# A decoder layer on one core: mixer output with tokens on partitions, first loads and first-stage VectorE work in another order

**Trace summary.** One profiled execution on the slowest core, in us unless ns is written; L12 is line 12 of the kernel. 1 busy time (PEld: TensorE's weight loads), 2 busy tenths in 40 slices (PEclk: granted clock), 3 DMA queues, 4 the chain that ended last, 5 costly groups with the idle time before them and its releaser, 6 DMA issues.

```text
span 326.1 us, 5700 instructions
## 1 busy us (share of the span) xinstructions
PE 274.2 (84%) x1600; PEld 219.9 (67%) x1600; DVE 203.7 (62%) x775; ACT 188.7 (58%) x402; POOL 122.7 (38%) x170
## 2 busy tenths in 40 slices
PE   1999999898989999999989989953978959999900
PEld 1986757475567788888977879742766748788700
DVE  1571537285576899989978987997258514444306
ACT  1336556555576878876766777630466636777600
POOL 7249736460201000102710560073027775565620
PEclk9999999999999999999999999995579989999955
DMA  6999999000005230000100010011213133222138
GB/s 185 355 202 195 206 199 175 2 0 2 0 0 193 67 120 12 0 1 10 52 9 0 28 41 3 0 49 42 60 36 72 50 89 99 77 68 55 35 100 286
DMA packets 32701, 25.87 MB, mean 79 GB/s; under 512 B 3149, under 2 KB 29202, under 8 KB 32416
## 3 DMA queue, kind: packets, MB, share of 16 engines
q1 hardware_dynamic: 28256, 20.24, 27.6%
q0 software_dynamic: 2304, 4.24, 3.9%
q10 hardware_dynamic: 2112, 1.05, 1.1%
HBM read 11.65 MB, written 14.39 MB: 80 GB/s over the span
## 4 chain that ended last, share of the span: by engine, by line
PE 45%; DVE 21%; POOL 10%; issue 9%; DMA 9%; ACT 4%; SPq 1%; DVEq 0%; POOLq 0%
POOL dispatched L495 6%; DVE X L872 6%; PE bank L1101 4%; PE num L1138 4%; PE bank L245 4%; PE bank L247 3%; PE num L1079 3%; PE bank L246 3%; PE num L1230 3%; POOL expert_out L515 3%; DMA dispatched<-rows,slot_i 3%; PE bank L1013 3%; PE bank L1044 2%; PE bank L1006 2%; PE num L245 2%
## 5 line engine op out<-in xcount | busy, mean ns | idle before, releaser
L1138 PEld LDWEIGHTS num<-kvw_sb,q 128*128 128x128 f32 x512 | 66.3, 192 | 16.0 <-ACT q L531 6.4
L872 DVE SCALAR_TENSOR_TENSOR X<-num,rden,X 128x128 f32<-128x128 f32 x256 | 72.1, 344 | 6.6
L1138 PE MATMUL num<-kvw_sb,q 128*128 128x130 f32 x512 | 70.0, 280 | 6.0 <-DVE X L872 5.5
L495 POOL DMA_INDIRECT dispatched<-rows,slot_i x32 | 31.5, 983 | 61.5 <-DVE slot_i L945 52.6
L515 POOL DMA_INDIRECT expert_out<-yo,xb x40 | 39.0, 976 | 36.6 <-ACT yo L660 19.9
L622 ACT ACTIVATE relu_z<-bank 128x512 f32<-128x512 f32 x64 | 37.9, 593 | 17.1 <-PE bank L247 16.6
L531 ACT ACTIVATE q<-relu_z 128x512 f32<-128x512 f32 x64 | 40.4, 632 | 5.9 <-ACT relu_z L622 0.4
L245 PE MATMUL bank<-y2T_hi,feat_hi 128*128 128x512 f32 x64 | 30.9, 483 | 1.3 <-ACT relu_z L622 1.1
L987 DVE TENSOR_TENSOR hid<-bank,silu_g 128x256 f32<-128x256 f32 x40 | 16.9, 424 | 20.4 <-ACT silu_g L652 20.4
L652 ACT ACTIVATE silu_g<-bank 128x256 f32<-128x256 f32 x40 | 15.4, 384 | 20.4 <-PE bank L247 20.4
L675 DVE SCALAR_TENSOR_TENSOR xT_lo<-num,xT_hi 128x128 fp32r<-128x128 f32 x40 | 11.6, 289 | 23.8 <-ACT xT_hi L531 23.8
(11 more groups left out here) (188 smaller groups left out, 532.5 us busy)
## 6 DMA issues: line engine op xcount, KB each, us to landing
dispatched<-pad_row SPq DMA_DIRECT2D x3, 2795.0 KB, 34.2
xb<-dispatched SPq DMA_DIRECT2D x40, 65.0 KB, 1.8
wgu_raw<-in_wgu SPq DMA_DIRECT2D x8, 256.0 KB, 2.9
y_back<-expert_out SPq DMA_DIRECT2D x4, 512.0 KB, 4.9
X<-in_x ACTq DMA_DIRECT2D x4, 256.0 KB, 6.3
wkv_sb<-in_wkv SPq DMA_DIRECT2D x4, 256.0 KB, 7.3
wqo_sb<-in_wqo SPq DMA_DIRECT2D x1, 1024.0 KB, 9.1
wd_sb<-in_wd SPq DMA_DIRECT2D x1, 1024.0 KB, 4.8
```

The lines of the kernel that those rows point to most:

```text
L495: g.indirect_dma_start(out=xs, out_offset=bass.IndirectOffsetOnAxis(ap=slot_i[:, t, k:k + 1], axis=0), in_=rows[:, k, t, :], in_offset=Non ...
L872: v.scalar_tensor_tensor(tile_of(n, t), banks[:, t // 2, t % 2, 0:P], rden[:, h % 2, t:t + 1], tile_of(n, t), ALU.mult, ALU.add).then_inc( ...
L1138: nc.tensor.matmul(num[:, 2 * (h % 2) + t // 2, HA * (t % 2):HA * (t % 2 + 1)], q[:, h % 4, part], kvw_h, start=True, stop=True).then_inc( ...
```

**Starting point.**

| | before |
|---|---|
| median of 3 runs | 329.47 us (328.36 to 329.84) |
| profiled execution: time, span | 327.85 us, 326.1 us |
| TensorE matmul busy | 274.2 us (84%) |
| VectorE busy | 203.7 us (62%) |
| ScalarE busy | 188.7 us (58%) |
| GpSimd busy | 122.7 us (38%) |

**Reference program.**

```python
def _L0_attn_ref(x, Wu, bu, Wv, bv, Wo, bo, zero, pos):
    shortcut = x
    xn = _simple_rmsnorm(x)
    u = jax.nn.silu(jnp.einsum('nbe,de->nbd', xn, Wu) + bu)
    v = jax.nn.silu(jnp.einsum('nbe,de->nbd', xn, Wv) + bv)
    ...
    oh = _toeplitz_causal_fft(vh, zero, pos)
    ...
    o = u * o
    out = jnp.einsum('nbd,ed->nbe', o, Wo) + bo + shortcut
    return out
...
x = x + _L0_attn_ref(_layernorm(x, axis=-1), ...)
x = x + _L0_xattn_ref(_layernorm(x, axis=-1), ctx_1024, ...)
x = x + _L0_ffn_ref(_layernorm(x, axis=-1), ...)
```

**Change tried.**

- The mixer's output matmuls use `acc` as the stationary operand, in four parts of 128 tokens, so that tokens come out on partitions. The eviction `outT` on ScalarE and the transposes `out_back` on TensorE go; VectorE's residual reads the matmul's bank directly.
- The bias becomes a 128x128 tile, and GpSimd adds it to the shortcut of each batch, between the shortcut and the next batch's `xn`.
- Loads: batch 0 of X and the context go on ScalarE's queue; the other batches of X go on SyncE's, behind the weights; `wqo` is loaded in quarters.
- VectorE: the moments of batches 1, 2 and 3 are taken inside the first iteration of the loop, after `keys(0, 0)`, `keys(0, 1)` and `keys(0, 2)`, instead of during the folding. `xn` of batch 0 moves ahead of two `wvo_low`. `keys(n+1, 0)` moves ahead of the product with u. Both older taps of the convolution move ahead of the residual.

```diff
             for g in range(NG):
                 sp.dma_start(wkv_sb[:, G * g:G * (g + 1), :], wkv[:, G * g:G * (g + 1), :]).then_inc(ld_wkv[g], 16)
-            sp.dma_start(ctxT_sb[:, :], ctxT).then_inc(ld_ctx, 16)
-            sp.dma_start(wqo_sb[:, :, :], wqo).then_inc(ld_wqo, 16)
+            for g in range(NG):
+                sp.dma_start(wqo_sb[:, G * g:G * (g + 1), :], wqo[:, G * g:G * (g + 1), :]).then_inc(ld_wqo[g], 16)
             sp.dma_start(wuv_sb[:, :], wuv).then_inc(ld_wuv, 16)
+            sp.dma_start(X[:, TPB:2 * TPB, :], x_view[1, :, :, :]).then_inc(ld_x[1], 16)
...
+            for n in range(2, NB):
+                sp.dma_start(X[:, TPB * n:TPB * (n + 1), :], x_view[n, :, :, :]).then_inc(ld_x[n], 16)
...
                     g.tensor_scalar(X[:, i, :], X[:, i, :], ln1[:, ONE_RSTD, i:i + 1], ln1[:, SHIFT, i:i + 1],
                                     ALU.mult, ALU.add).then_inc(shortcut_done, 1)
+                if n == 0:
+                    pool.wait_ge(ld_biaso, 16)
+                pool.wait_ge(shortcut_done, TPB * (n + 1))
+                g.tensor_tensor(X[:, TPB * n:TPB * (n + 1), :], X[:, TPB * n:TPB * (n + 1), :],
+                                bias_o[:, :].unsqueeze(1).broadcast_to([P, TPB, P]), ALU.add).then_inc(biased, 1)
                 if n + 1 < NB:
...
-            for n in range(NB):
-                act.dma_start(X[:, TPB * n:TPB * (n + 1), :], x_view[n, :, :, :]).then_inc(ld_x[n], 16)
+            act.dma_start(X[:, 0:TPB, :], x_view[0, :, :, :]).then_inc(ld_x[0], 16)
+            act.dma_start(ctxT_sb[:, :], ctxT).then_inc(ld_ctx, 16)
...
-            def mixer_output(n):
-                act.wait_ge(o_full, n + 1)
-                if n:
-                    act.wait_ge(t_full, t_job("out", n - 1) + 1)
-                a.activation(outT[:, :], o_bank, ACT.Identity, bias=bias_o[:, 0:1]).then_inc(outT_done, 1)
...
             first_moments(0)
-            wk_low(0)
-            wk_low(1)
-            first_moments(1)
-            wk_low(2)
-            wk_low(3)
+            for g in range(NG):
+                wk_low(g)
...
-            first_moments(2)
             wvo_low(0)
             wvo_low(1)
-            first_moments(3)
-            wvo_low(2)
-            wvo_low(3)
...
                 v.tensor_scalar(xn[:, t, :], X[:, t, :], moments[:, t, 0:1], ln1[:, SCALE, t:t + 1],
                                 ALU.subtract, ALU.mult).then_inc(xn_done, 1)
+            wvo_low(2)
+            wvo_low(3)
...
-                dve.wait_ge(t_full, t_job("out", n) + 1)
-                dve.wait_ge(shortcut_done, TPB * (n + 1))
+                dve.wait_ge(o_full, n + 1)
+                dve.wait_ge(biased, n + 1)
                 part = X[:, TPB * n:TPB * (n + 1), :].rearrange("p t c -> p (t c)")
-                v.tensor_tensor(part, part, t_bank, ALU.add).then_inc(t_free, 1)
+                v.tensor_tensor(part, part, o_bank, ALU.add).then_inc(o_free, 1)
...
+            keys(0, 0)
             for n in range(NB):
...
-                keys(0)
-                keys(1)
+                if n == 0:
+                    first_moments(1)
+                keys(n, 1)
+                if n == 0:
+                    first_moments(2)
                 if n >= 2:
                     dve.wait_ge(o_full, n - 1)
                 if n:
                     convolve(n)
-                    residual(n - 1)
                 if n >= 2:
                     convolve(n - 1)
-                keys(2)
+                if n:
+                    residual(n - 1)
+                keys(n, 2)
+                if n == 0:
+                    first_moments(3)
                 if n >= 3:
                     convolve(n - 2)
-                keys(3)
+                keys(n, 3)
...
                 if n:
                     y2T_low(n - 1)
+                if n + 1 < NB:
+                    keys(n + 1, 0)
                 dve.wait_ge(conv_step, steps[0])
                 v.tensor_tensor(acc[:, n % 2, :, :], acc[:, n % 2, :, :], u_sb[:, :, :], ALU.mult).then_inc(o_prod, 1)
...
-            pe.wait_ge(ld_wqo, 16)
             for g in range(NG):
+                pe.wait_ge(ld_wqo[g], 16)
                 pe.wait_ge(wk_lo_done, g + 1)
...
-            def out_back(n):
-                pe.wait_ge(outT_done, n + 1)
-                turn("out", n)
-                transposes(t_bank, [outT[:, P * t:P * (t + 1)] for t in range(TPB)]).then_inc(t_full, 1)
-
             def mixer_out(n):
...
-                for j in range(2):
-                    last = nc.tensor.matmul(o_bank, woa_sb[:, j, :], acc[:, n % 2, j, :], start=j == 0, stop=j == 1)
+                for t in range(TPB):
+                    part = slice(P * t, P * (t + 1))
+                    for j in range(2):
+                        last = nc.tensor.matmul(o_bank[:, part], acc[:, n % 2, j, part], woa_sb[:, j, :],
+                                                start=j == 0, stop=j == 1)
                 last.then_inc(o_full, 1)
```

More of the change, by code:

```diff
@@ L65, in decoder_kernel @@
         X = sb("X", [P, TILES, P])
-        bias_o = sb("bias_o", [P, 1])
+        bias_o = sb("bias_o", [P, P])
         woa_sb = sb("woa_sb", [P, 2, P])
@@ L74, in decoder_kernel @@
         router_sb = sb("router_sb", [P, E])
-        outT = sb("outT", [P, POS])
         y2 = sb("y2", [P, TPB, P])
@@ L187, in decoder_kernel @@
         ld_x = [sem(f"ld_x{n}") for n in range(NB)]
-        ld_proj, ld_wqo, ld_ctx, ld_wuv = map(sem, ("ld_proj", "ld_wqo", "ld_ctx", "ld_wuv"))
+        ld_proj, ld_ctx, ld_wuv = map(sem, ("ld_proj", "ld_ctx", "ld_wuv"))
+        ld_wqo = [sem(f"ld_wqo{g}") for g in range(NG)]
         ld_wkv = [sem(f"ld_wkv{g}") for g in range(NG)]
-        ld_small, ld_woa, ld_wd = map(sem, ("ld_small", "ld_woa", "ld_wd"))
+        ld_small, ld_biaso, ld_woa, ld_wd = map(sem, ("ld_small", "ld_biaso", "ld_woa", "ld_wd"))
         ld_moe = [sem("ld_moe_even"), sem("ld_moe_odd")]
@@ L202, in decoder_kernel @@
         wq_full, wq_hi_done, wq_lo_done = sem("wq_full"), sem("wq_hi_done"), sem("wq_lo_done")
-        xn_done, shortcut_done = sem("xn_done"), sem("shortcut_done")
+        xn_done, shortcut_done, biased = sem("xn_done"), sem("shortcut_done"), sem("biased")
         uv_full, uv_evac = sem("uv_full"), sem("uv_evac")
@@ L208, in decoder_kernel @@
         conv_step, o_prod = sem("conv_step"), sem("o_prod")
-        o_full, outT_done = sem("o_full"), sem("outT_done")
+        o_full, o_free = sem("o_full"), sem("o_free")
         ln2_stats, ln2_moments, ln2_step, y2_done, y2T_hi_done = map(sem, ("ln2_stats", "ln2_moments", "ln2_step", "y2_done", "y2T_hi_done"))
@@ L238, in t_job @@
             for m in range(1, NB):
-                order += [("xn", m), ("out", m - 1), ("y2", m - 1)]
-            order += [("out", NB - 1), ("y2", NB - 1)]
+                order += [("xn", m), ("y2", m - 1)]
+            order += [("y2", NB - 1)]
             return order.index((kind, n))
@@ L264, in decoder_kernel @@
         CONSTS = 16 + RING
-        PE_MIXER, PE_OUT, PE_Y2, ACT_Y2, DVE_Y2, POOL_LN2 = 1, 2, 6, 6, 3, 2
+        PE_MIXER, PE_Y2, ACT_Y2, DVE_Y2, POOL_LN2 = 1, 6, 6, 3, 2
         SPLIT = (3, 4, 6, 7, 9, 10, 12, 13)
@@ L334, in _ @@
                 sp.dma_start(wkv_sb[:, G * g:G * (g + 1), :], wkv[:, G * g:G * (g + 1), :]).then_inc(ld_wkv[g], 16)
-            sp.dma_start(ctxT_sb[:, :], ctxT).then_inc(ld_ctx, 16)
-            sp.dma_start(wqo_sb[:, :, :], wqo).then_inc(ld_wqo, 16)
+            for g in range(NG):
+                sp.dma_start(wqo_sb[:, G * g:G * (g + 1), :], wqo[:, G * g:G * (g + 1), :]).then_inc(ld_wqo[g], 16)
             sp.dma_start(wuv_sb[:, :], wuv).then_inc(ld_wuv, 16)
-            for dst, src in ((bias_v[:, :], bv), (bias_u[:, :], bu), (bias_o[:, :], bo), (coef_sb[:, :, :], coef)):
+            sp.dma_start(X[:, TPB:2 * TPB, :], x_view[1, :, :, :]).then_inc(ld_x[1], 16)
+            for dst, src in ((bias_v[:, :], bv), (bias_u[:, :], bu)):
                 sp.dma_start(dst, src).then_inc(ld_small, 16)
-            sp.dma_start(router_sb[:, :], router).then_inc(ld_small, 16)
+            for n in range(2, NB):
+                sp.dma_start(X[:, TPB * n:TPB * (n + 1), :], x_view[n, :, :, :]).then_inc(ld_x[n], 16)
+            for dst, src in ((coef_sb[:, :, :], coef), (router_sb[:, :], router)):
+                sp.dma_start(dst, src).then_inc(ld_small, 16)
+            sp.dma_start(bias_o[:, :], bo).then_inc(ld_biaso, 16)
             sp.dma_start(woa_sb[:, :, :], woaT).then_inc(ld_woa, 16)
@@ L540, in _ @@
                 copy(wvo_hi[:, POS * g:POS * (g + 1)], fold_bank[g]).then_inc(wvo_hi_done, 1)
-            act.wait_ge(ld_small, 16 * 5)
+            act.wait_ge(ld_small, 16 * 4)
             act.wait_ge(consts, CONSTS)
@@ L582, in _ @@
                     a.activation(dst, uv_bank[i % 2], ACT.Silu, bias=bias[:, i % 2:i % 2 + 1]).then_inc(uv_evac, 1)
-                    if n and i == 0:
-                        mixer_output(n - 1)
```

(33 more changed lines are left out.)

**Effect.** New time over old: 1.0229, so slower.

| | before | changed |
|---|---|---|
| median of 10 runs | 328.79 us (328.10 to 330.04) | 336.72 us (333.48 to 338.28) |
| ratio to before, 95% interval | | 1.0229 [1.0194, 1.0265] |
| profiled execution: time, span | 327.85, 326.1 us | 336.32, 334.5 us |

A forecast was written before the change was run, and what follows sets the result against it. TensorE was taken to bound the first stage, busy about 95% of 7 to 97 us. Terms: +10 + 1.5 - 2.9 - 1.8 - 0.3 = +6.5 us, giving 336.0 us, range 331.0 to 341.0; slower 0.87.

The forecast's parts named there:

- VectorE's third kp: VectorE's step on the third context product, which TensorE must reach first; ends near 30 us, before at 31.42.
- moments at 31.5 us: VectorE takes batch 3's moments only after its third context-product step; ready near 31.5 us, where they were at 20.48.
- xn at 48.6 us: GpSimd's ten operations, batch 0's shortcut, bias addition and batch 1's normalization, laid end to end, finish at 48.6 us.
- The first weights: Loads less crowded at the start let the first weights land some 2 us earlier.
- The chain: GpSimd's ten operations on the moments of batches 1 to 3 need 9.4 us, as before.
- The bias addition: GpSimd's new addition takes about 1.74 us, estimated from the shortcut with equally many elements.
- 10 us at the second context product: TensorE starts its second context product, before at 39.47 us, about 10 us later, after transposing batch 1's xn.
- The clock behind the pause: TensorE's clock may start low after so long a pause; 1.5 us added.
- 2.9 us of waits for kp: TensorE's five waits for VectorE's context-product step, 3.9 us, go; one lies inside the new pause, so 2.9 us saved.
- 1.8 us of transposes of the mixer's output: On TensorE four groups of transposes at 0.44 us go, saving 1.8 us.
- 0.3 us at the last residual: ScalarE's eviction goes at the last residual, saving some tenths, 0.3 us in the sum.
- The rival was a real case: Batch 1's xn comes before TensorE wants it, leaving only gains and earlier start: about 323 us; faster given 0.07.

**Why the prediction was right.**

**The main cause.** VectorE takes the moments of batch 3 only in the loop, at 31.5 us instead of 20.4. GpSimd makes the normalizing factors of batches 1, 2 and 3 in one chain of ten operations that waits for all twelve tiles, so xn of batch 1, which needs only its own four tiles, is ready at 48.6 us instead of 35.8, and TensorE stands still for 11.6 us. With the moments put back into the folding and all else changed, the time was 322.3 us, where the changed kernel took 336.7 and, beside that run, the kernel before 330.1. With the moments alone moved in the kernel before, it was 339.9 us. So that one part costs 10 us in the kernel before and about 14 in the changed one, and the rest of the change saves 8. With the moments left late but the factors of batch 1 made in a chain of their own, the wait was gone and the time 325.2 us: the late moments cost through the joint chain.

**The wait was found by following the order of one engine's program.** The prediction traced it from VectorE's third kp (its step on the third context product), which TensorE releases, over the moments, GpSimd's chain, shortcut, bias addition and xn to TensorE's transposes. Each link was a duration of the trace, laid end to end from a later start: moments at 31.5 us and xn at 48.6 us were forecast, 31.5 and 48.6 measured. That both fit so closely is partly luck. The first weights were to land 2 us earlier and landed 0.9 earlier; the third kp still came in time, because the first context product followed 13.2 us behind them instead of 14.2, for a reason that was not looked for. The chain took 10.75 us instead of 9.4, mostly because one multiplication that took 0.21 us took 1.62. The bias addition took 1.26 us and xn 3.14, where 1.74 and 4.22 had been put in.

**What the wait cost TensorE.** Forecast were 10 us at the second context product; by the chain of waits it started 10.3 us later, and the transposes of xn ahead of it 10.0 us later (48.65 against 38.65). The wait itself is longer, 11.6 us, because the earlier start and the earlier first kp only brought TensorE to it sooner.

**The clock behind the pause.** 1.5 us were added, with no row behind the number, because TensorE's clock might start low. It did: the granted clock was 0.55 in the 5.4 us after the pause, and instructions took 0.43 us instead of 0.23. The term was too small: from the transposes to the mixer's first matmul TensorE took 5.0 us, and 2.7 with the moments put back into the folding, where its clock stayed at 1.00. So the lower clock cost 2.3 us. The Trainium skill, "TensorE: Matmul & The Clock Gate", Part 1, section "What's actually happening", gives the array 1.2 GHz when idle and 2.4 GHz when busy; the trace agrees, with the same instruction at 0.43 and 0.23 us.

**What is given back.** Forecast were 2.9 us of waits for kp, 1.8 us of transposes of the mixer's output and 0.3 us at the last residual, 5.0 in all. The traces show 5.4 us between the mixers of batch 0 and batch 3, and 0.4 ahead of them (from the transposes of xn to the first mixer the kernel before took 3.1 us, the changed one at the full clock 2.7). All 3.9 us of waits for kp are gone: the one beside the pause, for which the forecast left out 1.0, was 0.2 us long. Three groups of transposes make 1.3, and 0.6 us are put down to nothing here. The mixer's output in eight pieces takes TensorE 1.78 us instead of 1.72, so the pieces cost nearly nothing. At the mixer of batch 3 the changed kernel was 6.5 us late (10.0 + 2.3 - 5.8), the number of the forecast's sum; that it is the same is luck, for the clock cost 0.8 us more than was put in and the gains up to there were 0.8 larger than all that was forecast, of which a fourth group of transposes and the last residual still lay ahead.

**The rival was a real case.** If xn came before TensorE wanted it, the prediction gave 323 us. The changed kernel with its moments put back into the folding is that case and took 322.3 us.

**What the sum missed.** The end comes 2.1 us later still, and this was not foreseen; that the forecast of 336.0 us lies within 0.7 of the measured 336.7 owes something to its start from 329.47, where the median of ten runs is 328.79. From the first store of an expert's rows to the end of the span the kernel before took 86.2 us and the changed one 88.3. The kernel before with only the moments moved took 86.7; the changed kernel with its moments early, with the bias addition later or with the chain split took 88.4, 88.1 and 88.9, by one trace of each. So it goes not with the wait but with another part of the change, though no line of the experts' code was changed. In the changed kernel TensorE is busy 66.4 us in that stretch against 64.3, at a mean granted clock of 0.85 against 0.88, which is as much as the loss. But with the bias addition later both were as before (64.1 us, 0.88) and the stretch still took 88.1 us, so the clock alone does not explain it. Which part, and by what, was not tried and stays open.

**A rival that fell.** The new work on GpSimd could have been the cost. With the bias addition moved behind xn the wait fell from 11.6 to 10.2 us and the time stayed at 335.1 us.

**What to carry to other kernels.**

When a producer is moved later, look for consumers that batch: a chain made once for many tiles waits for the last tile, and every tile behind it inherits that time, even one whose own inputs were long there. Lay the chain's durations from the new start up to the engine that bounds the stage, and compare with the time at which that engine asks. Here a chain for batch 1 alone removed the wait, but the chain for the rest then stood in the way of other work on the same engine: with batch 1's factors made first the kernel took 325.2 us, with the moments merely taken early 322.3.

**What the runs showed of the hardware that was not expected.**

- A short pause was followed by TensorE's lower clock: with GpSimd's chain split in two (batch 1's factors first), 1.72 us of waiting in a stretch of 3.4 us with 1.77 us busy was followed by a granted clock of 0.53 for 3.6 us. Waits of 1.0 us in the kernel before, with busy stretches around them, left it at 1.00.
- The granted clock in the rows doesn't show the first microseconds. In the kernel before it reads 1.00 from 7 to 25 us, yet a 77x512 product's instruction takes 0.43 us at 21.91 and 0.23 us at 25.01.
- GpSimd's time for one and the same operation varies: one tile of xn (128x128) took 0.785 to 4.151 us in the changed kernel. One multiplication in the chain took 0.21 us with VectorE's product with u (128x1024, 1.2 us) elsewhere; where that product ran, it took 1.62 us in the changed kernel, 1.62 with the bias addition later and 0.44 in the kernel before with late moments, and each time it ended 0.06 to 0.07 us behind VectorE's product. The prediction's 9.4 us for the chain came from a stretch without that product. Powers are its slow part in the chain: 1.04 us for 4 elements in each partition and 1.67 for 8 (chain split), 2.30 for 12 (changed kernel), where a multiplication of 12 takes 0.21.
